# Combining stage of an attention and expert kernel: three groups mixed ahead of measuring, one buffer set for each group, projection before turning

## The diff under test

- Mixing is done three groups ahead of measuring (`AHEAD` = 3) in place of two, and the sum goes back into `back[:, g, 0]`, where the scaled rows lie. The buffer `mix` and the wait that guarded it are gone.
- `out`, `stats`, `moments`, `var`, `rstd` and `moved` have a place for each of the eight groups, and the waits that guarded them are gone. The four semaphores of the stores become one.
- PE does projection(g) first and then turn_mix(g+2); turn_mix(0) and turn_mix(1) come ahead of the loop.
- ACT does scale(g+3), turn(g+2) and norm(g-1) in a round.

Nothing is computed in another way, and the number of instructions in the stage is the same.

```diff
-        RING = 4
+        AHEAD = 3
...
             for g in range(GROUPS):
                 pool.wait_ge(S["var_ready"], g + 1)
-                wait(pool, S["done"], g - 1)
...
-            scale(0)
-            scale(1)
-            turn(0)
+            for g in range(AHEAD):
+                scale(g)
+                if g:
+                    turn(g - 1)
             for g in range(GROUPS):
+                if g + AHEAD < GROUPS:
+                    scale(g + AHEAD)
                 if g + 2 < GROUPS:
-                    scale(g + 2)
-                if g + 1 < GROUPS:
-                    turn(g + 1)
-                norm(g)
+                    turn(g + 2)
+                if g:
+                    norm(g - 1)
+            norm(GROUPS - 1)
...
                 dve.wait_ge(S["scaled"], g + 1)
-                wait(dve, S["mT_ready"], g - 1)
...
-                    last = v.scalar_tensor_tensor(mix[:, g % 2, t], back[:, g, 1, t], weight, back[:, g, 0, t], ALU.mult, ALU.add)
+                    last = v.scalar_tensor_tensor(back[:, g, 0, t], back[:, g, 1, t], weight, back[:, g, 0, t], ALU.mult, ALU.add)
...
-                wait(dve, stored[g % RING], 16 * (g // RING))
...
-            mixing(0)
-            mixing(1)
+            for g in range(AHEAD):
+                mixing(g)
             for g in range(GROUPS):
                 measure(g)
-                if g + 2 < GROUPS:
-                    mixing(g + 2)
+                if g + AHEAD < GROUPS:
+                    mixing(g + AHEAD)
                 move(g)
...
-            turn_mix(0)
-            for g in range(GROUPS):
-                if g + 1 < GROUPS:
-                    turn_mix(g + 1)
+            def project(g):
                 pe.wait_ge(S["mT_copied"], g + 1)
                 wait(pe, S["f_used"], g - 1)
...
+            turn_mix(0)
+            turn_mix(1)
+            for g in range(GROUPS):
+                project(g)
+                if g + 2 < GROUPS:
+                    turn_mix(g + 2)
```

More of the change, by code:

```diff
@@ L1753, in combine @@
         wf = mem.wf
-        RING = 4
+        AHEAD = 3
         back = sb("back", [P, GROUPS, TOP, GT, D])
-        mix, mixT, out = sb("o_mix", [P, 2, GT, D]), sb("o_mixT", [P, 2, KD, 512]), sb("o_out", [P, RING, GT, D])
-        stats, moments = sb("o_stats", [P, 2, GT, 6]), sb("o_moments", [P, 2, GT, 2])
-        var, rstd, moved = (sb(f"o_{n}", [P, 2, GT]) for n in ("var", "rstd", "moved"))
+        mixT, out = sb("o_mixT", [P, 2, KD, 512]), sb("o_out", [P, GROUPS, GT, D])
+        stats, moments = sb("o_stats", [P, GROUPS, GT, 6]), sb("o_moments", [P, GROUPS, GT, 2])
+        var, rstd, moved = (sb(f"o_{n}", [P, GROUPS, GT]) for n in ("var", "rstd", "moved"))
         turned, projected = ps("o_turned", [P, 2, 2, 512]), ps("o_projected", [P, 2, 2, 512])
-        names = "scaled mix_ready mT_ready mT_copied f_ready f_used stats_ready moments_ready var_ready rstd_ready moved_ready done".split()
+        names = "scaled mix_ready mT_ready mT_copied f_ready f_used stats_ready moments_ready var_ready rstd_ready moved_ready done stored".split()
         S = {n: sem(f"o_{n}") for n in names}
-        fetched, stored = [sem(f"o_fetched{g}") for g in range(GROUPS)], [sem(f"o_stored{j}") for j in range(RING)]
+        fetched = [sem(f"o_fetched{g}") for g in range(GROUPS)]
         tiles_of = lambda bank: bank.rearrange("p a (c d) -> p (a c) d", d=D)
@@ L1773, in _ @@
                 sp.wait_ge(S["done"], g + 1)
-                sp.dma_start(io.out[:, GT * g:GT * g + GT, :], out[:, g % RING]).then_inc(stored[g % RING], 16)
-            for j in range(RING):
-                sp.wait_ge(stored[j], 16 * GROUPS // RING)
+                sp.dma_start(io.out[:, GT * g:GT * g + GT, :], out[:, g]).then_inc(S["stored"], 16)
+            sp.wait_ge(S["stored"], 16 * GROUPS)
         @block.gpsimd
@@ L1781, in _ @@
                 pool.wait_ge(S["var_ready"], g + 1)
-                wait(pool, S["done"], g - 1)
-                nc.gpsimd.tensor_tensor(rstd[:, g % 2], var[:, g % 2], mem.minus_half[:, 0:GT], ALU.pow).then_inc(S["rstd_ready"], 1)
+                nc.gpsimd.tensor_tensor(rstd[:, g], var[:, g], mem.minus_half[:, 0:GT], ALU.pow).then_inc(S["rstd_ready"], 1)
         @block.scalar
@@ L1802, in norm @@
                 for t in range(GT):
-                    last = a(out[:, g % RING, t], out[:, g % RING, t], ACT.Identity,
-                             bias=moved[:, g % 2, t:t + 1], scale=rstd[:, g % 2, t:t + 1])
+                    last = a(out[:, g, t], out[:, g, t], ACT.Identity,
+                             bias=moved[:, g, t:t + 1], scale=rstd[:, g, t:t + 1])
                 last.then_inc(S["done"], 1)
-            scale(0)
-            scale(1)
-            turn(0)
+            for g in range(AHEAD):
+                scale(g)
+                if g:
+                    turn(g - 1)
             for g in range(GROUPS):
+                if g + AHEAD < GROUPS:
+                    scale(g + AHEAD)
                 if g + 2 < GROUPS:
-                    scale(g + 2)
-                if g + 1 < GROUPS:
-                    turn(g + 1)
-                norm(g)
+                    turn(g + 2)
+                if g:
+                    norm(g - 1)
+            norm(GROUPS - 1)
         @block.vector
@@ L1830, in measure @@
                 dve.wait_ge(S["f_ready"], g + 1)
-                wait(dve, stored[g % RING], 16 * (g // RING))
-                v.tensor_tensor(out[:, g % RING], tiles_of(projected[:, g % 2]), mem.xs[:, GT * g:GT * g + GT, :], ALU.add).then_inc(S["f_used"], 1)
+                v.tensor_tensor(out[:, g], tiles_of(projected[:, g % 2]), mem.xs[:, GT * g:GT * g + GT, :], ALU.add).then_inc(S["f_used"], 1)
                 dve.wait_ge(S["f_used"], g + 1)
                 for t in range(GT):
-                    last = v.bn_stats(stats[:, g % 2, t], out[:, g % RING, t])
+                    last = v.bn_stats(stats[:, g, t], out[:, g, t])
                 last.then_inc(S["stats_ready"], 1)
@@ L1839, in measure @@
                 for t in range(GT):
-                    last = v.bn_aggr(moments[:, g % 2, t], stats[:, g % 2, t])
+                    last = v.bn_aggr(moments[:, g, t], stats[:, g, t])
                 last.then_inc(S["moments_ready"], 1)
                 dve.wait_ge(S["moments_ready"], g + 1)
-                v.tensor_scalar(var[:, g % 2], moments[:, g % 2, :, 1], 1e-5, None, ALU.add).then_inc(S["var_ready"], 1)
+                v.tensor_scalar(var[:, g], moments[:, g, :, 1], 1e-5, None, ALU.add).then_inc(S["var_ready"], 1)
             def move(g):
                 dve.wait_ge(S["rstd_ready"], g + 1)
-                v.scalar_tensor_tensor(moved[:, g % 2], moments[:, g % 2, :, 0], -1.0, rstd[:, g % 2], ALU.mult, ALU.mult).then_inc(S["moved_ready"], 1)
-            mixing(0)
-            mixing(1)
+                v.scalar_tensor_tensor(moved[:, g], moments[:, g, :, 0], -1.0, rstd[:, g], ALU.mult, ALU.mult).then_inc(S["moved_ready"], 1)
+            for g in range(AHEAD):
+                mixing(g)
             for g in range(GROUPS):
                 measure(g)
-                if g + 2 < GROUPS:
-                    mixing(g + 2)
+                if g + AHEAD < GROUPS:
+                    mixing(g + AHEAD)
                 move(g)
@@ L1865, in turn_mix @@
                     for k in range(KD):
-                        last = turn(turned[:, g % 2, k, P * t:P * t + P], mix[:, g % 2, t, P * k:P * k + P], mem.ident[:])
+                        last = turn(turned[:, g % 2, k, P * t:P * t + P], back[:, g, 0, t, P * k:P * k + P], mem.ident[:])
                 last.then_inc(S["mT_ready"], 1)
-            turn_mix(0)
-            for g in range(GROUPS):
-                if g + 1 < GROUPS:
-                    turn_mix(g + 1)
+            def project(g):
                 pe.wait_ge(S["mT_copied"], g + 1)
```

## The computation

```python
topk_out = jnp.take_along_axis(expert_outputs, top_k_indices[..., None], axis=2)
topk_w = jnp.take_along_axis(gating, top_k_indices, axis=-1)
mixed = jnp.sum(topk_w[..., None] * topk_out, axis=2)
return mixed @ Wf + bf
...
x = _layernorm(x + _L1_ffn_ref(x, ...), axis=-1)
```

## The kernel as it stood

| | us |
|---|---|
| median of 3 runs | 3713.98 (3707.38 to 3714.71) |
| the profiled execution, its own time | 3713.03 |
| its span, first to last instruction | 3711.2 |
| start of `combine` (first DMA issue) in the span | 3607.7 |
| from there to the end of the span | 103.5 |

### Profiler output for the unedited kernel

The page is one execution under the profiler, slowest core; times in us unless marked ns, Lnnn a source line. Parts: engine busy times, 40 slices in busy tenths (PEclk is TensorE's granted clock), DMA queues, the critical chain, the costliest instruction groups (busy, mean ns, idle before and its releaser), DMA issues. The chain is left out here.

```text
span 3711.2 us, 54032 instructions
## 1 busy us (share of the span) xinstructions
PE 3382.9 (91%) x20436; PEld 2184.6 (59%) x20437; DVE 2263.4 (61%) x2737; ACT 1716.7 (46%) x3176; POOL 400.9 (11%) x474
## 2 busy tenths in 40 slices
PE   6699999999999999968884999999999996899985
PEld 3333333333333333325653999999999996566654
DVE  4588888888888888516886344434344442444434
ACT  3267777777777777733231222222232222322223
POOL 1000000000000000011220111111111110343320
PEclk9789999999999999959997999999999996899997
DMA  4601122111111121020000000000000006111123
GB/s 146 147 14 27 27 33 33 27 26 27 27 27 27 30 34 15 1 85 0 0 0 24 1 0 0 0 0 0 0 0 0 0 0 244 34 45 45 45 70 102
DMA packets 68484, 126.23 MB, mean 34 GB/s; under 512 B 12544, under 2 KB 43392, under 8 KB 64896
## 3 DMA queue, kind: packets, MB, share of 16 engines
q1 hardware_dynamic: 61440, 105.58, 12.2%
q0 software_dynamic: 6912, 18.88, 1.7%
HBM read 89.56 MB, written 34.60 MB: 33 GB/s over the span
## 5 line engine op out<-in xcount | busy, mean ns | idle before, releaser
L511 DVE TENSOR_REDUCE top<-search 128x2 f32<-128x1024 f32 x1024 | 1207.3, 1221 | 163.5 <-PE search L550 159.2
L497 ACT ACTIVATE probs<-scoresT 128x512 f32<-128x512 f32 x2048 | 1065.1, 602 | 352.1 <-PE scoresT L561 349.8
L561 PE MATMUL scoresT<-qst,kst 49*128 49x512 f32 x2048 | 760.1, 456 | 27.5 <-ACT probs L497 9.1
L561 PEld LDWEIGHTS scoresT<-qst,kst 49*128 49x128 f32 x2048 | 345.6, 189 | 679.8 <-ACT probs L497 596.3
L550 PE MATMUL search<-kst,qst 48*128 48x512 f32 x2048 | 634.2, 450 | 40.5 <-DMA kst<-k_parts 20.3
L575 PE MATMUL outT<-probs,vstage 128*32 128x512 f32 x4096 | 561.8, 621 | 1.1
L550 PEld LDWEIGHTS search<-kst,qst 48*128 48x128 f32 x2048 | 284.1, 190 | 79.2 <-DVE top L511 36.3
L458 POOL COPY vstage<-values 128x272 f32<-128x272 f32 x32 | 13.6, 426 | 1417.3 <-PE outT L575 1320.2
L1103 DVE COPY attn<-B 128x1024 f32<-128x1024 f32 x32 | 39.2, 1225 | 207.9 <-PE B L1228 207.9
L575 PEld LDWEIGHTS outT<-probs,vstage 128*32 128x32 f32 x4096 | 82.5, 109 | 137.9 <-ACT probs L497 78.7
L1703 PE MATMUL m_first<-e_w,m_xT 128*128 x288 | 137.2, 599 | 0.3 <-issue 0.3
(11 more groups left out here) (284 smaller groups left out, 5270.5 us busy)
## 6 DMA issues: line engine op xcount, KB each, us to landing
kst<-k_parts SPq DMA_DIRECT2D x192, 128.0 KB, 5.0
qst<-q_parts SPq DMA_DIRECT2D x192, 64.0 KB, 4.2
e_w<-in_L_ffn_W SPq DMA_DIRECT2D x3, 4096.0 KB, 28.1
q_parts<-parts SPq DMA_DIRECT2D x16, 512.0 KB, 3.2
k_parts<-parts SPq DMA_DIRECT2D x16, 512.0 KB, 4.8
back<-y_rows SPq DMA_DIRECT2D x16, 512.0 KB, 8.8
xs<-in_L_attn_x SPq DMA_DIRECT2D x2, 2048.0 KB, 13.8
x_rows<-xs SPq DMA_DIRECT2D x1, 4096.0 KB, 14.5
```

The lines of the kernel that those rows point to most:

```text
L497: nc.scalar.activation(probs[:, kt % RING, b], bank_of(("keys", s, QB * kt + b))[:], ACT.Exp).then_inc(p_ready, 1)
L511: v.reduce_max(both, bank_of(("search", s, i))[:], AX.X).then_inc(two_used, 1)
L561: nc.tensor.matmul(bank_of(what)[:], kst[HALF * g:HALF * g + STACK + 1, s % RING, P * kt:P * kt + P], qst[HALF * g:HALF * g + STACK + 1, s ...
```

## A guess before measuring

PE and DVE taking turns in `combine` bound the kernel. 3627.59 + five rounds of 4.86 + two of 4.48 + 10.04 = 3670.89 us of span, giving 3673.7 us; range 3666 to 3685.

## On the chip

Faster: a run takes 1.0% less time than it did.

The changed kernel took 3673.34 us (median of four runs, 3672.90 to 3673.47); beside it the kernel before took 3711.01 us (four runs, 3707.38 to 3714.71). The ratio is 0.9895, with a 95% interval of 0.988 to 0.991: faster, by 1.1%, and clear of no change. The profiled execution took 3673.22 us with a span of 3671.2 us, against 3713.03 and 3711.2 before.

The account below looks back on a forecast made before the run.

Parts of the forecast that it names:

- Turn-taking of PE and DVE bounds the stage: In `combine`, PE waited 47.1 us for DVE's mixing and DVE 46.7 us for PE's projection; rounds of 11.5 us.
- The order on PE moves nothing: PE's loop in `combine`: both kernels issue turnings and projections in the same order, so this edit costs 0.
- DVE becomes the bound, 4.86 us: New round on DVE: measuring 3.19, mixing 1.59 and the move 0.08 us, sum 4.86 us.
- PE's round, 4.4 us: New round on PE: projection 3.45 and turning 0.88 us, plus about 0.1 us of handing over.
- Turning 0.88 us, an estimate: PE's turning of one group at the higher clock, taken as half of the 1.76 us seen before the clock rose.
- The lead-in does not change: Start of `combine`: nothing changes until the first measuring at 3627.59; the third mixing falls into DVE's 7.26 us of idle time.
- Buffers and their waits at nothing: Removed waits on stores, norm and turning of two groups ago: none ended late before, so 0 us.
- ACT has 0.3 us to spare: ACT's round of scale 1.59, copy 1.00 and norm 1.98 us sums to 4.57 us, 0.3 under DVE's.
- The tail, 10.04 us: End of `combine`: from the eighth measuring's start at 3701.16 to the span's end at 3711.2, kept as 10.04 us.
- Case A: Rival: PE's granted clock keeps falling in `combine`; swinging 3685 us, chance 0.09; wholly low 3699 us, chance 0.03.
- Case B: Rival: PE and DVE fall back into taking turns in `combine`, time 3714 us, chance 0.03.
- Case C: Rival: a late load holds ACT's scale(g+3), and with it PE and the stores; slower, about 3728 us, chance 0.01.

Follow-up runs that it names:

- Order alone: Kernel before with only DVE's and ACT's changed order and mixing in place, old rings and waits kept; 3669.99 us, ratio 0.987.
- the warm start: Changed kernel plus 16 unused matmuls on PE ahead of the first turning; stage 60.11 us, whole kernel 3680.92 us, ratio 0.991.

## Afterwards

### Why the prediction was right, point by point

The predicted time was 3673.7 us, and 3673.34 was measured. That close an agreement is partly luck: a term of the sum was 0.2 us short, the five rounds together 0.1 too long, the median that it starts from was 3 us lower when timed again, and the whole kernel varies by several us. What the luck doesn't touch is the stage: 40.3 us less were predicted, 40.2 measured.

- *Turn-taking of PE and DVE bounds the stage.* Right. Putting the lead back to two gives the old 103.4 us, whatever the rest of the change does.
- *The order on PE moves nothing.* Right: turnings and projections follow each other in the same order in both timelines, and with the old text of PE's loop ("Order alone") the stage takes 63.16 us.
- *DVE becomes the bound, 4.86 us.* Measured 4.84. Less work on DVE shortens the round until PE ends last.
- *PE's round, 4.4 us.* As the pace at which PE repeats, right: 4.33 where nothing holds it. As the way from a mixing's end to DVE's next start, too short. The 3.45 us of the projection ran from the end of one projection to the end of the next; from its own start to DVE's release it is 3.62, which with the turning's 0.93 makes 4.55 and leaves DVE 0.2 us of cover and not 0.4. This is the term that was mis-sized, and it shows in the sixth interval. I put both rounds without mixing at 4.48; for the first of them PE still has a turning and a whole projection from the mixing's end, and DVE waited for it: turning 0.93 and projection 3.62 from 3652.10 make 3656.65, the interval is 4.66.
- *Turning 0.88 us, an estimate.* From its start to the projection's 0.93 where PE had waited for it, 0.87 where it had not.
- *The lead-in does not change.* 19.89 us against 19.87. The third mixing fell into DVE's idle time, of which 4.22 us of 7.26 are left.
- *Mixing in place costs nothing.* 1.67 us for four, as before.
- *Buffers and their waits at nothing.* Right by both experiments on them.
- *ACT has 0.3 us to spare.* Right as far as the order stands: 0.26 us of idle time ahead of its copy at 3643.55. What the prediction didn't price is that this order is needed: with norm ahead of the copy the stage is 15.6 us longer.
- *The tail, 10.04 us.* 10.03.
- *Case A, a swinging clock.* It didn't come about. With PE's idle time of 0.29 us a round the clock stayed at 1.00; where PE idled 3.59 us, in the experiment on ACT's order, the clock did fall. So the swing of A is real; the changed kernel left it no long wait. The Trainium skill (TensorE: Matmul & The Clock Gate, "A second HAM failure mode: psum-queue depth-cycling") tells of a clock that swings because of short idle moments between groups of matmuls. The swing didn't come with this kernel's pattern of 4.5 us of work and 0.3 of idle.
- *Case B* would have needed a dependence overlooked; the copy behind the norm is one of that kind, and its experiment shows how B looks in part: every second interval 8.6 to 11.3 us. *Case C* had no part: ACT waited for two loads, 16.3 us, as before.
- *The range, 3666 to 3685.* Right for the measured run. The medians of the same kernel in two sets of runs are 3673.3 and 3679.9, so that the spread of the kernel, not the terms of the sum, takes most of it. How the bounds of the terms make 3666 to 3679 is not worked out in the prediction: added one to another they reach from 3663 (2 us for the first projection, 2 for the mixing, 6.6 for the runs) to 3680 (2 for the turning, 1.5, 2 and 0.7).

### What to carry to other kernels

When two engines wait for each other about equally and neither is busy for more than half of a round, look at whether the operation that feeds the next step stands behind the one that consumes the last; moving it ahead by one more group costs no instruction and turns a sum of two engines' work into the longer of the two. Such a lead has to be given in every queue that the chain passes, here ACT's as well as DVE's, since one copy behind one norm cost 15.6 of the 40.2 us. Buffers are to be enlarged where a wait on them shows, and here none did.

### What the hardware showed beyond expectation

- Matmuls that nobody reads, put into PE's waits, made the old order 12.1 us faster, by holding the granted clock at 1.00; 16 of them ahead of the first turning took 2.6 us off the start.
- In the changed kernel waits of 0.29 us in each round left the clock at 1.00. One of 1.93 us, between the first two turnings of the warm start, left it there too (1.00 from 3622 to 3640). One of 3.59 us was followed by a projection at the lower level, 6.54 us for what takes 3.62.
- The pattern of rises and falls of the clock is the same to 0.03 us in two kernels of the same order, round by round (11.18, 12.42, 11.18, 10.88, 12.24, 11.19 and 11.15, 12.39, 11.18, 10.86, 12.24, 11.18), while in the middle of the kernel the window from 1660 to 2000 us differs by 8.6 us of PE's time between two profiles of one and the same kernel. Why it does so was not tried.
